# Macaron block (FFN, mLSTM cell, FFN) on one core: SBUF tensors in another order, layer-norm moments on GpSimd, normalisation one slot later

## The edit

The mean and variance of a tile are made from the raw statistics of its two interleaved halves by five GpSimd operations, and the `bn_aggr` of VectorE (4 a block) and the waits before them go. The normalisation of block n+2 stands in slots 12 to 15 in place of 11 to 14. Small tensors are allocated ahead of `staging`, or in the cell behind the large ones, with a filler of 32 bytes, so that the tensors of 2048 bytes a partition, or a multiple of it, all begin at one address modulo 2048 (`staging` and `gate_parts` apart). `Handover`, which makes the moments of the first block of a phase, stays as it is. Before the change `gate_parts` (1664 bytes) lies between `staging` and `qk_hi`, and a row of small tensors lies between `out_buffer` and `x_first` and the tensors of the phases.

```diff
--- before.py
+++ after.py
@@ -166,7 +166,7 @@
     STATS_AT = (0, 1, 2, 4)
     O_AT = (2, 3, 5, 6)
     SQUARES_AT = (7, 8, 9, 10)
-    NORM_AT = 11
+    NORM_AT = 12
     RESIDUAL_FIRST_AT = 2
     SECOND_NORM_AT, SECOND_STATS_AT, SECOND_TURN_AT = 2, (6, 7, 8, 9), (7, 8, 10, 11)
     P_BEFORE = 13
@@ -199,6 +199,7 @@
         h_hi, h_lo = sb("h_hi", [P, RING, TOK], F32R), sb("h_lo", [P, RING, TOK], F32R)
         stats = sb("stats", [P, TILES, 6])
         mv = sb("mv", [P, TILES, 2])
+        sums, half_gap = sb("sums", [P, TILES, 2]), sb("half_gap", [P, TILES])
         veps = sb("veps", [P, TILES])
         rstd = sb("rstd", [P, TILES])
 
@@ -208,7 +209,7 @@
         h_bank = [ctx.enter_context(nc.psum_tensor(f"{name}_hb{i}", [P, TOK], F32)) for i in range(RING)]
 
         loaded = [sem("loaded0"), sem("loaded1")]
-        stats_raw, stats_done, veps_done, rstd_done = sem("stats_raw"), sem("stats_done"), sem("veps_done"), sem("rstd_done")
+        stats_raw, moment_link, rstd_done = sem("stats_raw"), sem("moment_link"), sem("rstd_done")
         xn_done, xb_done, squares_moved = sem("xn_done"), sem("xb_done"), sem("squares_moved")
         MOVES = 16 * (P // SQ) ** 2
         turned, xt_hi_done, xt_lo_done = sem("turned"), sem("xt_hi_done"), sem("xt_lo_done")
@@ -305,9 +306,22 @@
         def _(pool):
             def deviation(n):
 
-                pool.wait_ge(stats_done, (n + -1).count(TILES, TILES))
-                nc.gpsimd.tensor_tensor(veps[:, :], mv[:, :, 1], weights["ln_eps"][:, 0:TILES], ALU.add).then_inc(veps_done, 1)
-                pool.wait_ge(veps_done, (n + -1).count(1, 1))
+                LINKS = 6
+                links = [0]
+
+                def link(ins):
+                    links[0] += 1
+                    ins.then_inc(moment_link, 1)
+                    pool.wait_ge(moment_link, (n + -1).count(LINKS, links[0]))
+
+                pool.wait_ge(stats_raw, (n + -1).count(TILES, TILES))
+                link(nc.gpsimd.tensor_tensor(sums[:, :, :], stats[:, :, 1:3], stats[:, :, 4:6], ALU.add))
+                link(nc.gpsimd.tensor_tensor(mv[:, :, :], sums[:, :, :], weights["of_halves"][:, :, :], ALU.mult))
+                link(nc.gpsimd.tensor_tensor(half_gap[:, :], stats[:, :, 1], mv[:, :, 0], ALU.subtract))
+                link(nc.gpsimd.tensor_tensor(half_gap[:, :], half_gap[:, :], half_gap[:, :], ALU.mult))
+                link(nc.gpsimd.tensor_tensor(veps[:, :], half_gap[:, :], mv[:, :, 1], ALU.add))
+                link(nc.gpsimd.tensor_tensor(veps[:, :], veps[:, :], weights["ln_eps"][:, 0:TILES], ALU.add))
+                assert links[0] == LINKS
                 nc.gpsimd.tensor_tensor(rstd[:, :], veps[:, :], minus_half[:, 0:TILES], ALU.pow).then_inc(rstd_done, 1)
 
             def with_bias(n, first=False):
@@ -391,9 +405,6 @@
                     dve.wait_ge(loaded[n.parity], (n.turn() + n.parity) * 16)
                 nc.vector.bn_stats(stats[:, j], x_slot[n.parity][:, j]).then_inc(stats_raw, 1)
 
-            def tile_moments(j):
-                nc.vector.bn_aggr(mv[:, j], stats[:, j]).then_inc(stats_done, 1)
-
             def tile_norm(n, number, j):
                 if j == 0:
                     dve.wait_ge(rstd_done, (n + -1).count(1, 1))
@@ -440,35 +451,25 @@
                 for t in range(KD):
                     turn_from_bank(n, t)
                     if t == 1:
-                        next_statistics(n, 0)
+                        tile_stats(n + 1, 0)
                 if split_here:
                     staging.low(dve, 1)
-                next_statistics(n, 1)
+                tile_stats(n + 1, 1)
                 p_evac(n)
                 if split_here:
                     staging.low(dve, 2)
-                next_statistics(n, 2)
-
-            def next_statistics(n, j):
-                tile_stats(n + 1, j)
-                dve.wait_ge(stats_raw, j + 1)
-                tile_moments(j)
+                tile_stats(n + 1, 2)
 
             def step(n, number, first, ahead, stats_ahead):
                 stats_at = SECOND_STATS_AT if number == 0 else STATS_AT
                 for j in range(FT):
-                    moments_of = stats_at.index(j - 1) if stats_ahead and j - 1 in stats_at else None
-                    if moments_of is not None:
-                        dve.wait_ge(stats_raw, (n + 1).count(TILES, moments_of + 1))
                     dve.wait_ge(h_hi_done, n.count(FT, j + 1))
                     nc.vector.tensor_tensor(h_lo[:, j % RING], h_bank[j % RING][:, :], as_f32(h_hi[:, j % RING]), ALU.subtract)\
                         .then_inc(h_lo_done, 1)
                     if not first and j == RESIDUAL_FIRST_AT:
                         residual(n + -1, O_AT.index(j))
                     if number == 0 and j == 0:
-                        next_statistics(n, TILES - 1)
-                    if moments_of is not None:
-                        tile_moments(moments_of)
+                        tile_stats(n + 1, TILES - 1)
                     if stats_ahead and j in stats_at:
                         tile_stats(n + 2, stats_at.index(j))
                     if number == 0 and 0 <= j - SECOND_NORM_AT < TILES:
@@ -637,7 +638,6 @@
         x_ln = this.x[:, :, :].rearrange("p (u c) d -> p u c d", u=2)
         x_res, y_out = weights["out_buffer"][:, 0:2], weights["out_buffer"][:, 2:4]
         xt_hi, xt_lo = sb("xt_hi", [P, KD, TOK], F32R), sb("xt_lo", [P, KD, TOK], F32R)
-        stats, mv, veps, rstd = sb("stats", [P, 2, 6]), sb("mv", [P, 2, 2]), sb("veps", [P, 2]), sb("rstd", [P, 2])
         q_s = sb("q_s", [P, G, TOK])
         q_parts, k_parts = sb("q_parts", [P, 2, G, TOK], F32R), sb("k_parts", [P, 2, G, TOK], F32R)
 
@@ -646,23 +646,24 @@
         q_d = sb("q_d", [P, 2, G, TOK])
         k_t = sb("k_t", [P, G, TOK])
         k_w = sb("k_w", [P, 2, 2, H * DK])
+        og = sb("og", [P, 2, D])
+        e_d = sb("e_d", [P, 2, G, TOK])
+        h, ho = sb("h", [P, D]), sb("ho", [P, D])
+        hot_hi, hot_lo = sb("hot_hi", [P, KD, C], F32R), sb("hot_lo", [P, KD, C], F32R)
+        gate, gate_sum = sb("gate", [H, 2, TOK]), sb("gate_sum", [GATES, TOK])
+        log_f, d_sum = sb("log_f", [H, TOK]), sb("d_sum", [H, TOK])
+        rows = sb("rows", [96, TOK])
+        stats, mv, veps, rstd = sb("stats", [P, 2, 6]), sb("mv", [P, 2, 2]), sb("veps", [P, 2]), sb("rstd", [P, 2])
         v1 = sb("v1", [P, 2, 2, H, DV1])
-        og = sb("og", [P, 2, D])
-        gate, gate_sum = sb("gate", [H, 2, TOK]), sb("gate_sum", [GATES, TOK])
         m_run = sb("m_run", [H, TOK + 1])
-        log_f, d_sum = sb("log_f", [H, TOK]), sb("d_sum", [H, TOK])
         zeros = sb("zeros", [H, 1])
-        rows = sb("rows", [96, TOK])
         cols = sb("cols", [P, 2, 2, ROWS])
         e_m = sb("e_m", [P, 2, 2, H])
         e_last = sb("e_last", [P, 2, H])
-        e_d = sb("e_d", [P, 2, G, TOK])
         state, new_part = sb("state", [P, G, DV1]), sb("new_part", [P, 2, G, DV1])
         state_bd = sb("state_bd", [P, G, HG, DV1])
         den, rden = sb("den", [P, G, HG]), sb("rden", [P, G, HG])
-        h, ho = sb("h", [P, D]), sb("ho", [P, D])
         h_stats, h_mv, h_veps, h_rstd = sb("h_stats", [P, 6]), sb("h_mv", [P, 2]), sb("h_veps", [P, 1]), sb("h_rstd", [P, 1])
-        hot_hi, hot_lo = sb("hot_hi", [P, KD, C], F32R), sb("hot_lo", [P, KD, C], F32R)
         keep_m, keep_c = sb("keep_m", [H, 1]), sb("keep_c", [P, 1])
 
         wb = [psum(f"wb{i}", [P, 512]) for i in range(2)]
@@ -1521,6 +1522,22 @@
         cell_parts = {"gate": wgate, "qk": wqk, "vo": wvo, "out": wout}
         sources = {f"ffn1 {k}": d for k, d in ffn_parts.items()} | cell_parts | {f"ffn2 {k}": d for k, d in ffn_parts.items()}
 
+        rows = {"mask": (mask, [P, P]), "head_mask": (head_mask, [P, 4]), "ln_w": (ln_w, [P, D]), "ln_b": (ln_b, [P, D])}
+        early = {"b2_half": (b2, [P, D]), "gate_bias": (gate_bias, [40, 1]), "ident": (ident, [P, P]), "b1": (b1, [P, b1.shape[1]])}
+        TO_SCALE = ("b2_half", "gate_bias")
+        filled = {"minus_half": -0.5, "ln_eps": LN_EPS, "cell_eps": CELL_EPS}
+        weights = {}
+        for k, (_, shape) in (rows | early).items():
+            if shape != [P, D]:
+                weights[k] = sb(f"w_{k}", shape)
+        for k in filled:
+            weights[k] = sb(k, [P, 4])
+        weights["of_halves"] = sb("of_halves", [P, 4, 2])
+        first_mv, first_stats = sb("first_mv", [P, 4, 2]), sb("first_stats", [P, 4, 6])
+        first_veps, first_rstd = sb("first_veps", [P, 4]), sb("first_rstd", [P, 4])
+        table_seed, table_asked = sb("table_seed", [P, 1]), sem("table_asked")
+        sb("line_filler", [P, 8])
+
         WIDTH = Staging.WIDTH
 
         def ffn_order(name):
@@ -1545,17 +1562,10 @@
         staging.place["ffn2 V1"] = tuple(t[:, 0:F] for t in vo)
         staging.place["ffn2 U2"] = tuple(t[:, F:F + u2.shape[1]] for t in vo)
 
-        weights = {"out_buffer": sb("out_buffer", [P, 4, D])}
```

(20 more changed lines are left out.)

## The program it belongs to

```python
x = x + 0.5 * ffn(layernorm(x), U1, V1, b1, U2, V2, b2)     # x: 8 x 1024 x 512, f32
x = x + mlstm(layernorm(x), Wq, Wk, Wv, Wog, Wi, bi, Wf, bf, ln_w, ln_b, Wout)
x = x + 0.5 * ffn(layernorm(x), U1, V1, b1, U2, V2, b2)

def layernorm(x, eps=1e-05):
    m = mean(x, -1); v = var(x, -1)
    return (x - m) / sqrt(v + eps)

def ffn(x, U1, V1, b1, U2, V2, b2):                          # 512 -> 128 -> 2048 -> 128 -> 512
    P = x @ U1
    H = gelu(P @ V1 + b1)
    Q = H @ U2
    return Q @ V2 + b2
```

## Baseline

| | us |
|---|---|
| median of 3 executions | 2027.88 (2026.63 to 2028.09) |
| the profiled execution's own time | 2029.14 |
| its span in the trace | 2027.3 |
| TensorE busy | 1979.4 (98%) |
| VectorE busy | 1689.3 (83%) |
| ScalarE busy | 1230.9 (61%) |
| GpSimd busy | 587.7 (29%) |
| 300 to 400 us (first FFN): TensorE / VectorE / GpSimd | 99.98 / 85.58 / 21.03 |
| 1000 to 1100 us (cell): the same | 100.00 / 86.26 / 36.46 |
| 1700 to 1800 us (second FFN): the same | 100.00 / 83.98 / 21.95 |

### One profiled run, no edit

How to read it: one execution, slowest core, us unless ns; L and a number is a source line. 1 busy time by engine, 2 the same in 40 slices (tenths; PEclk the granted TensorE clock), 3 DMA queues, 4 the chain that set the end, 5 groups by cost and what they waited for, 6 DMA issues and landing times. The chain is left out here.

```text
span 2027.3 us, 36748 instructions
## 1 busy us (share of the span) xinstructions
PE 1979.4 (98%) x11520; PEld 1681.6 (83%) x11520; DVE 1689.3 (83%) x3301; ACT 1230.9 (61%) x2444; POOL 587.7 (29%) x655
## 2 busy tenths in 40 slices
PE   6999999998999999999999999999997999999998
PEld 4788888886988888888889898888886788888886
DVE  7888888884888888888888888888887788888885
ACT  5888878884544444454535444444443778888776
POOL 3221222211243424242434333342424211222210
PEclk9999999998999999999999999999997999999999
DMA  4544444444565555656564646555563344444431
GB/s 166 128 114 106 117 115 120 105 114 140 158 171 175 152 185 153 185 155 182 160 177 151 176 152 174 165 162 180 151 193 113 91 107 112 115 114 123 103 83 63
DMA packets 339136, 284.00 MB, mean 140 GB/s; under 512 B 246960, under 2 KB 255680, under 8 KB 327184
## 3 DMA queue, kind: packets, MB, share of 16 engines
q1 hardware_dynamic: 333584, 273.55, 47.9%
q10 hardware_dynamic: 5328, 9.52, 1.6%
q0 software_dynamic: 176, 0.34, 0.0%
HBM read 169.83 MB, written 84.15 MB: 125 GB/s over the span
## 5 line engine op out<-in xcount | busy, mean ns | idle before, releaser
L464 DVE TENSOR_TENSOR ffn_h_lo<-ffn_hb,ffn_h_hi 128x512 fp32r<-128x512 f32 x512 | 351.0, 686 | 75.2 <-ACT ffn_h_hi L370 60.3
L366 ACT ACTIVATE ffn_hb<-ffn_hb,w_b 128x512 f32<-128x512 f32 x512 | 336.4, 657 | 56.8 <-PE ffn_hb L511 47.3
L370 ACT ACTIVATE ffn_h_hi<-ffn_hb 128x512 fp32r<-128x512 f32 x512 | 307.1, 600 | 16.2
L913 ACT ACTIVATE cell_wt<-cell_wt,cell_cols 128x128 f32<-128x128 f32 x512 | 159.5, 392 | 29.4 <-DVE cell_wt L1094 29.4
L309 POOL TENSOR_TENSOR ffn_veps<-ffn_mv,ln_eps 128x4 f32<-128x4 f32 x30 | 6.8, 227 | 575.7 <-DVE ffn_mv L395 575.7
L818 POOL TENSOR_TENSOR cell_state_bd<-cell_state,w_head_mask 128x260 f32<-128x260 f32 x126 | 76.8, 631 | 291.2 <-DVE cell_state L1133 254.5
L1282 PE MATMUL cell_wb<-vo_hi,cell_xt_hi 128*128 128x512 f32 x384 | 158.0, 411 | 0.7 <-ACT cell_og L893 0.7
L1284 PE MATMUL cell_wb<-vo_lo,cell_xt_hi 128*128 128x512 f32 x384 | 150.9, 393 | 0.0
L1283 PE MATMUL cell_wb<-vo_hi,cell_xt_lo 128*128 128x512 f32 x384 | 150.0, 391 | 0.0
L1400 PEld LDWEIGHTS cell_n_b<-cell_v,cell_a 128*128 128x128 f32 x1024 | 137.1, 195 | 7.9
L1282 PE MATMUL cell_wb<-cell_xt_hi,qk_hi 128*128 128x256 f32 x512 | 143.4, 280 | 0.0
(11 more groups left out here) (198 smaller groups left out, 5863.3 us busy)
## 6 DMA issues: line engine op xcount, KB each, us to landing
cell_d_wide<-cell_d_scratch SPq DMA_DIRECT2D x32, 1024.0 KB, 5.4
ffn_moved<-ffn_xn SPq DMA_DIRECT2D x448, 64.0 KB, 2.3
cell_k_stack<-cell_k_scratch SPq DMA_DIRECT2D x96, 256.0 KB, 6.0
cell_q_stack<-cell_q_scratch SPq DMA_DIRECT2D x96, 256.0 KB, 8.2
x_after_ffn<-out_buffer SPq DMA_DIRECT2D x16, 1024.0 KB, 3.8
x_first<-x_after_ffn SPq DMA_DIRECT2D x32, 512.0 KB, 9.2
out_buffer<-x_after_ffn SPq DMA_DIRECT2D x32, 512.0 KB, 4.1
cell_q_scratch<-cell_q_parts SPq DMA_DIRECT2D x32, 512.0 KB, 2.8
```

The source lines that it names most:

```text
L366: nc.scalar.activation(bank[:, :], bank[:, :], ACT.Gelu_apprx_tanh, bias=b1[:, j:j + 1]).then_inc(gelu_done, 1)
L370: nc.scalar.activation(h_hi[:, j % RING], bank[:, :], ACT.Copy).then_inc(h_hi_done, 1)
L464: nc.vector.tensor_tensor(h_lo[:, j % RING], h_bank[j % RING][:, :], as_f32(h_hi[:, j % RING]), ALU.subtract)\
L913: last = nc.scalar.activation(wt[:, g, j, c], wt[:, g, j, c], ACT.Exp, bias=cols[:, n.parity, c, r:r + 1])
```

## A guess before measuring

TensorE was taken to set the end in all three phases. Savings of 4 to 5 us in the first FFN, 8 in the second and 3 in the cell made 16 us less, 2012 us, range 2001 to 2026.

## Timing with the edit

The edit saved 0.63% of the run time.

The kernel after takes 2015.22 us (2014.88 to 2016.32, 4 executions) against 2027.51 us for the kernel before (2026.63 to 2028.09, now 4 executions); the ratio is 0.9937, 95% interval 0.9925 to 0.9949. Its profiled execution has a span of 2012.9 us, 14.4 less than the profiled execution before, which at 2029.14 us lay 1.6 above its kernel's median.

A forecast was written before the change was run, and what follows sets the result against it.

The forecast's parts named there:

- TensorE's waits for h_lo: First FFN: two waits a block shrink, 0.3 us a block, 4 to 5 us; second FFN: hidden waits partly return, about 27.45 us.
- The pace of TensorE in the second FFN: Second FFN: equal addresses modulo 2048 bring matmuls from 0.233 to the first FFN's 0.227 us; 8 us less, returning waits included.
- the second wait: First FFN, late in the block: TensorE waits for h_lo behind slot 11's normalisation (0.54 us); moving the normalisation takes it away.
- fear of GpSimd's longer chain: FFN blocks: seven small GpSimd operations delay the bias additions and lengthen the 1.26 us low part; 0.3 us lost a block.
- The cell, the step that failed: Cell: a few of its products are in the second FFN's position and gain from the new addresses; an estimated 3 us less.
- its rival, which ended at 2036 us: Addresses don't set the pace, new offsets slow VectorE or cell products, GpSimd's chain delays; slower by over 0.2% had 0.07.
- The sum: Whole kernel: first FFN 4 to 5 us, second FFN 8, cell 3; together 16 us less, 2012 us.

## Looking back

### Why the prediction was right in its sum and wrong in its terms

Forecast were 2012 us (2001 to 2026) and faster with 0.82; measured were 2015.22 us, 12.3 us less. The main cause: each FFN was held back by something else, and both went. In the first, TensorE's waits for h_lo went with the bn_aggr of VectorE (27.78 to 27.20 us a block); in the second, the slow pace of the matmuls went with the new addresses, and the waits that it had covered did not come up (27.98 to 27.20). The cell paid for the new addresses (33.01 to 33.24 us a block). In the trace the first FFN lost 8.5 us, the second 11.9, and the cell gained 6.0; part of each is the granted clock at the turns between the phases, which differs from execution to execution.

Distances below are the address of a phase's tensors less that of the weights, modulo 2048 bytes.

- **The pace of TensorE in the second FFN.** Forecast: the matmuls were 0.233 us apart there against 0.227 in the first FFN only because the weights and the other operand began at different addresses modulo 2048. That is shown. With the change of work alone the second FFN stayed at 27.98 us a block; with the tensors of the kernel after shifted so that they lay 576 bytes below the weights again, it went from 27.20 back to 27.98 us; with the change of work alone and a distance of 512 bytes it fell from 27.98 to 27.20. With the addresses alone it was 27.80, waits included. What was too strict is "modulo 2048": distances of 0, 512 and 1024 bytes all gave 0.227 us.
- **TensorE's waits for h_lo (the low part of a hidden tile, made by VectorE), the mis-sized term.** Forecast were waits shorter by 0.3 us a block in the first FFN, and 27.45 us a block in the second, since part of the waits would come up there. They went entirely: 27.20 us a block in both. The forecast credited the later normalisation with the second wait and gave the missing bn_aggr only "a little". With bn_aggr left on VectorE the later normalisation is indeed worth 0.28 us a block (27.80 to 27.52); but the missing bn_aggr are worth another 0.32, and without them both waits are gone whatever the slot, so that in the kernel after the later slot adds nothing. The bn_aggr on VectorE are 0.17 us each, four a block, in the stretch in which it works without a pause; without them the last residual ends 12.86 us after the start of `p_lo` (the low part of P, early in a block) instead of 13.61 (324.10 to 336.96 and 329.80 to 343.41 us). GpSimd's bias additions (b2/2 onto the input tiles), which start behind that residual, then end at 342.10 us, and the first low part of the turned input starts at 342.14, 0.04 us later. It starts 18.04 us after p_lo, and before it was 18.03 (347.83): the bn_aggr did not hold it back themselves, they only made it meet GpSimd, where it took 1.26 us in place of 0.65. With bn_aggr put back alone that low part took 1.27 us again and a block 27.52; with the normalisation put back alone nothing changed (ratio to before 0.9936 against 0.9937). The forecast's fear of GpSimd's longer chain was idle, but narrowly: it ended at 336.95 us, together with the last residual at 336.96. The measured gain is 8.5 us for a forecast of 4 to 5 in the first FFN, and 11.9 for 8 in the second.
- **The cell, the step that failed.** Forecast: a few of its products are in the same position as the matmuls of the second FFN, 3 us less. It took 6.0 us more, and by its blocks 7.5 (0.23 us, 32 times). Its products of 256 columns, in which the weights are the stationary operand and the turned input moves past them as in most products of the FFN, follow at 0.114 us with a distance of 576 bytes and at 0.1195 with equal addresses. With the change of work alone and, in the cell, only xt_hi and xt_lo (the two parts of the turned input) brought to the weights' address, they went to 0.1195 us as well. A block has 48 of them: 48 x 0.0056 is 0.27 us, of which the 24 output products give back 0.03. The conclusion from 512 columns to 256 was drawn without a row that bore on it, and the trace of before had one: 0.113 us is half of 0.227, so there was no slow pace to get rid of. The forecast named slower products of the cell only as part of its rival, which ended at 2036 us; that part came true. The cell's products of the turned input with vo_hi and vo_lo, of 512 columns, did not gain from equal addresses either: 1152 of them in 24 blocks took 272.4 us before and 272.5 after.
- **The sum.** Forecast were 4.5 + 8 + 3, measured in the trace 8.5 + 11.9 - 6.0. Each of the three terms was off by more than the 3 us by which the time missed: 4 and 4 too little, 9 too much. That they nearly cancel is luck.
- **The two halves are worth more together.** The work alone gave a ratio of 0.9957, the addresses alone 1.001, both 0.9937. In the second FFN the slow pace hid the waits, and the waits took the place of the slow pace: 27.98 us a block with the work alone, 27.80 with the addresses alone, 27.20 with both. Without a single wait for h_lo before, the second FFN had 21 in 300 us once the addresses alone were changed.

The low part that takes twice its time when it meets GpSimd is what the Trainium skill says in "GPSIMD Engine Reference", section "1. Specifications": GpSimd shares its SBUF interfaces with VectorE and contends with instructions that have two SBUF inputs. The trace agrees: the tensor_tensor with xn and xt_hi, both in SBUF, took 1.26 us where it started 0.72 us before the bias additions ended, and 0.65 right behind them. On the pace of TensorE, the Trainium skill, "TensorE: Matmul & The Clock Gate", section "Part 2: What happens when you issue a matmul", says that TensorE has two independent SBUF read ports and that loading the next weights takes no read bandwidth from the running matmul. Read as a promise that the places of two tensors cost TensorE nothing, that would give 27.20 us a block in both FFNs. Here the distance cost 0.78 us in a block of 27.98, at a granted clock of 1.00, and the measurement decides. Which accesses get in each other's way isn't shown, so what it says of weight loads is neither confirmed nor refuted.

Open: by which path the distance acts (stationary against moving operand, or the accesses of the other engines to the tensors that moved with them), whether a multiple of less than 512 bytes would do as well, why 64 bytes above cost 0.003 us a matmul and 576 below 0.006, why the cell's products of 256 columns prefer the distance that slows those of 512, and why the cell, with its tensors 576 bytes below the weights at other absolute addresses, came only halfway back (0.117 us). The last means that the distance alone doesn't set the pace of the 256-column products.

### What to carry to other kernels

When TensorE is busy 100% in two phases, compare the distance from start to start of the same matmul in both: two levels at one granted clock can point at the operands' addresses, which is a matter of allocation order; try a distance of a multiple of 512 bytes, and check each shape by itself, because here it made the FFN's products of 512 columns faster, the cell's of 256 slower, and left others of 512 in the cell alone. Divide by the columns first: what already has the fast pace has nothing to gain. Short VectorE operations ahead of the one that starts GpSimd's work can cost time elsewhere: here four of 0.17 us put GpSimd's work back by 0.75 us, into a VectorE operation with two SBUF inputs, which then took 0.6 us longer. Compare phases by the length of their blocks at a clock of 1.00, not by where they begin and end. And price two limits of one phase together: taking away either alone may show nothing.

### What the runs showed of the hardware that was not expected

| tensors of the phase against the weights, bytes | FFN, 512 columns: us a matmul, block | cell, 256 columns: us a matmul |
|---|---|---|
| 0 | 0.227, 27.20 | 0.119 to 0.120 |
| 1024 above | 0.227, 27.20 | |
| 512 below | 0.227, 27.20 | |
| 64 above | 0.230, 27.58 | |
| 576 below, addresses of before | 0.233, 27.98 | 0.114 |
| 576 below, other addresses | 0.233, 27.98 | 0.117 |

In the cell, 0 was tried with all its large tensors and with xt_hi and xt_lo alone. The granted clock is 1.00 in all these stretches, and no wait is shown between the matmuls. The minimum, median and maximum ns of one high x low product of the cell, in the kernel before and in the kernel after, show the same difference:

```profile
L1283 PE MATMUL cell_wb<-cell_xt_hi,qk_lo x512: 276/276/415, 479.9 to 1504.3; 128*128 128x256 f32 x171
```

```profile
L1284 PE MATMUL cell_wb<-cell_xt_hi,qk_lo x512: 278/283/415, 470.9 to 1502.1; 128*128 128x256 f32 x171
```
